# Layer 1's gathered corners are weighed by ScalarE instead of VectorE, and GpSimd's gathers wait for less

## The chip, the cores and the metric

The kernel runs on all eight cores of one Trainium2 chip, without exchange between them. A run's time is the device time of its slowest core in microseconds (us). Five engines of a core work side by side and meet through semaphores: TensorE (PE in the rows, its weight loads PEld), VectorE (DVE), ScalarE (ACT), GpSimd (POOL) and SyncE (SP), which here only issues DMAs. GpSimd issues the gathers, which are DMAs too.

## The reference

Input x is (2, 32, 64, 64). Two layers, each added to its input, each on group-normalized x (one channel a group):

- Layer 0: a 3x3 convolution gives offsets for 4 sampling points and 4 logits a pixel; bilinear samples at those points are mixed by the softmax of the logits; then a 1x1 convolution, batch normalization and GELU.
- Layer 1: a deformable 3x3 convolution. A 3x3 convolution gives for each pixel and each of 9 taps an offset (two numbers) and a mask. Each tap reads the image bilinearly at its shifted place, that is from four corners with four weights, times the sigmoid of the mask; the 9 x 32 samples are contracted with `w_conv` to 32 channels.

What the change touches is layer 1's bilinear sum for three of the nine taps: sample = sum over four corners of weight(corner) x pixel(corner).

## The kernel before, in words

A core owns a quarter of one image: 16 rows of 64 pixels for layer 1, in NG1 = 2 groups of 512 pixels, each of TT = 4 tiles of 128 pixels, eight tiles in all. Layer 0 fills the first 115 us or so; its end (batch normalization, GELU) and the preparation of layer 1 run to about 137 us, layer 1's loop from there to about 184 us. The engines' orders are written out by hand in `build`, one program for each engine.

**Two ways of sampling.** In layer 1 the first GT = 3 taps are gathered and the other six are computed densely.

- *Gathered taps.* A table in memory holds for each place its four corner pixels (4 x 32 channels = 128 numbers). VectorE makes indices (`indices`, signal `index`) and weights (`corner_weights`, into `wgt`). GpSimd (`fetch1`, line 528) issues three gathers a tile, each 128 rows of 128 numbers, into `got1`; ahead of a tile's first gather it waits until all three of the tile before have landed. VectorE's `weigh_corners` (line 1495) multiplies the tile's 128x384 numbers by their weights in one instruction, into one of two buffers `prod`, and signals `used`. TensorE's `turn_corners` (line 1077) transposes and sums the four corners into PSUM.
- *Dense taps.* The six other taps are three pairs. For tile t and pair k TensorE's `interpolate` (line 1050) makes 11 candidate rows for two taps in one of two PSUM buffers (`ps_pair`, `ps_later`); VectorE's `weigh_pair_of_rows` (line 1366) multiplies them by row weights (`rhat`); after three pairs two additions (line 1379) halve the rows, and TensorE's `turn_rows` (lines 1063 and 1066) transposes and sums the rest. Interpolation n waits until product n-2 has been read, as there are two buffers.

**The loop.** For tile t TensorE does, in this order: interpolation 0 of tile t+1, a spreading matmul for the next group (`spread_columns`, line 1031) or a part of the earlier group's last convolution (line 1094), interpolation 1 of t+1, in the first group's second tile a further spreading matmul, `turn_rows` of t, interpolation 2 of t+1, `turn_corners` of t. VectorE (`apply_weights`) does product 0 of t+1, `weigh_corners` of t, products 1 and 2 of t+1, the two additions, and in the first group after tiles 0, 1 and 2 one step of the second group's places (coordinates, indices, corner weights, row weights). In tile 4 it also checks once how far the offsets reach (`top_offset`).

**ScalarE** in this stage: the convolution's copy (`copy_conv`, line 607), two sigmoids (line 686), for each spreading matmul an Abs and a Relu (`column_weights`, lines 708 and 710), for each tile the copy of the finished samples out of PSUM (`copy_samples`, line 696) and for each group the copy of the result (`copy_out`, line 703). Each spreading matmul waits for the Abs of the one before, as they share a PSUM bank. A sample copy frees the bank for `turn_rows` two tiles on.

In layer 0 ScalarE has five activations in a row, with a per-partition bias, for each slice of window weights (line 632, `exps0`).

Of the kernel before, what the change touches and what calls it, by code (L numbers as in the profile page):

```python
# [4 lines left out]
ALU = mybir.AluOpType  # L5
ACT = mybir.ActivationFunctionType
# [107 lines left out]
def build(nc, x, conv_x, win_x, table_own, table_other, early, middle, later, columns, out):  # L114
    with ExitStack() as ctx:
# [6 lines left out]
        def sem(name):  # L122
            return ctx.enter_context(nc.semaphore(name))
# [185 lines left out]
        hat_in = sem("hat_in")  # L309
        arrived = [[sem(f"arrived{l}{t}") for t in range(TT)] for l in range(1 + NG1)]  # L310
# [25 lines left out]
        v_added = sem("v_added")  # L336
        v_turned = sem("v_turned")
# [180 lines left out]
        def _(pool):  # L518
# [30 lines left out]
            def layer1():  # L549
# [4 lines left out]
                def fetch1(g):  # L554

                    pool.wait_ge(index, g + 1)
                    for t in range(TT):
                        if g == 0:
                            pool.wait_ge(used, t + 1)
                            pool.sem_inc(slot_taken, 1)  # L560
                        if t or g:
                            pool.wait_ge(arrived[1 + g][t - 1] if t else arrived[g][TT - 1], 16 * GT)
                        gather(table1, GT, g, t, arrived[1 + g][t], got1[g])
# [20 lines left out]
        def _(act):  # L584
# [89 lines left out]
            def layer1():  # L674
# [25 lines left out]
                def copy_out(g, u, bank=ps_o):  # L700

                    act.wait_ge(out_mm, g + 1)
                    nc.scalar.activation(fin[:, u, :], bank[:, 0:P], ACT.Copy).then_inc(out_copied, 1)
# [15 lines left out]
                for n in range(SPREADS):  # L719
                    column_weights(0, 0, n)  # L720
                copy_conv(NS + 1, 1, conv_raw, conv_sb, NS)
                sigmoids(1, 1)
                def group(g, u, more):

                    if more:
                        column_weights(g + 1, 1 - u, 0)
                    copy_samples(g, u, 0)
                    if more:
                        for k in range(1, SPREADS):
                            column_weights(g + 1, 1 - u, k)  # L730
                    copy_samples(g, u, 1)
                    copy_samples(g, u, 2)
                    if g:
                        copy_out(g - 1, 1 - u)
                    copy_samples(g, u, 3)

                for g in range(NG1):
                    group(g, g % 2, g + 1 < NG1)
# [460 lines left out]
        def _(dve):  # L1199
# [9 lines left out]
            def link(ins):  # L1209

                dve.wait_ge(chain[0], mark(ins))
# [99 lines left out]
            def corner_weights(l, slot, n, on, taps=None):  # L1311
# [10 lines left out]
                else:  # L1322
# [5 lines left out]
                link(nc.vector.tensor_tensor(wgt[:, slot, 0:4 * N].rearrange(corners, y=2, x=2),  # L1328
                                             fr[:, 0:N, :].unsqueeze(3).broadcast_to([P, N, 2, 2]),
                                             fr[:, N:2 * N, :].unsqueeze(2).broadcast_to([P, N, 2, 2]), ALU.mult))  # L1330
# [160 lines left out]

            def weigh_corners(g, t, u):

                dve.wait_ge(arrived[1 + g][t], 16 * GT)
                nc.vector.tensor_tensor(
                    prod[:, t % 2, 0:GT * P].rearrange("p (k s c) -> p s k c", k=CORNERS, c=C),
                    got1[g][t].rearrange("p (s k c) -> p s k c", s=GT, c=C),
                    wgt[:, u, 4 * GT * t:4 * GT * (t + 1)].rearrange("p (s k) -> p s k", s=GT).unsqueeze(3).broadcast_to(
                        [P, GT, CORNERS, C]), ALU.mult).then_inc(used, 1)
# [91 lines left out]
            def layer1():  # L1591
# [90 lines left out]
                def apply_weights(tile):  # L1682
# [5 lines left out]
                    if tile >= 2:  # L1688
                        dve.wait_ge(trans, tile - 1)
                    weigh_corners(g, t, u)  # L1690
# [176 lines left out]
```

## Time and profile before

| what | value |
|---|---|
| runs | 191.97, 195.00 and 195.38 us, median 195.0 |
| the profiled execution | 189.28 us; span of its slowest core, core 0, 187.5 us |
| spans of the eight cores | 185.5 to 187.5 us |
| busy on core 0, of its span | TensorE 80%, VectorE 76%, ScalarE 24%, GpSimd 16% |
| chain that ended last | TensorE 50%, VectorE 34%, DMA 6%, issue 4%, ScalarE 3% |

The span goes from the first to the last instruction of a core. A row of the order of time has the start and the duration of an instruction, or of equal ones that follow each other (x8); in brackets stands how long its engine was idle before it and what it waited for. A matmul in full precision shows as two passes, so the four matmuls of an interpolation are x8. An instruction's duration can overlap the next one's on the same engine, so what it takes from the engine's time is the distance between two starts, its pitch.

### The profile page before, as it was taken

To read this page: it belongs to the slowest core of one execution; us is meant where nothing else is said; L and a number is where in the kernel's file an instruction comes from. 1 tells how busy PE (TensorE), PEld (TensorE's weight loads), DVE (VectorE), ACT (ScalarE), POOL (GpSimd) and SP (SyncE) were. 2 spreads that over 40 slices of the span, in tenths; PEclk is the share of its full clock that TensorE was granted. 3 is DMA by queue.
4 is the path that set the end of the run, shared out by engine and by line. 5 is a ranking of instruction groups with operands and counts; after the bars stand their busy time and mean duration, and the time that the engine had idled before them with its cause. 6 is when DMAs were issued, how large, how long until landed. Compare 5 with 4: busy or idle time off the path is not lost.

```text
span 187.5 us, 3153 instructions; the slowest of 8 cores (185.5 to 187.5 us)
## 1 busy us (share of the span) xinstructions
PE 149.9 (80%) x1280; PEld 96.5 (52%) x1281; DVE 142.4 (76%) x242; ACT 45.9 (24%) x93; POOL 29.2 (16%) x34
## 2 busy tenths in 40 slices
PE   7237865964899967999679996899969997698962
PEld 2131455653666856658579772357525343344551
DVE  0523999999988999589999914665859889997850
ACT  3005240600112610136101133434542331111020
POOL 2000000040000000000000001010256654454600
PEclk9999997999999996999969998559999999999999
DMA  5999999991000000000000000004311111111100
GB/s 156 246 305 299 361 334 321 337 332 71 0 0 3 0 0 0 3 2 4 0 3 0 0 3 2 0 0 139 99 42 44 30 33 37 31 42 42 49 16 21
DMA packets 6618, 15.97 MB, mean 85 GB/s; under 512 B 821, under 2 KB 3382, under 8 KB 6471
## 3 DMA queue, kind: packets, MB, share of 16 engines
q1 hardware_dynamic: 5543, 13.81, 22.9%
q0 software_dynamic: 768, 1.57, 2.8%
q10 hardware_dynamic: 288, 0.35, 0.8%
q8 instruction: 11, 0.18, 0.4%
q14 instruction: 8, 0.07, 0.1%
HBM read 14.49 MB, written 1.23 MB: 84 GB/s over the span
## 4 chain that ended last, share of the span: by engine, by line
PE 50%; DVE 34%; DMA 6%; issue 4%; ACT 3%; SPq 0%; POOL 0%; DVEq 0%
PE ps_x L931 17%; DVE wprod L1478 14%; DMA xc<-in_conv_x 6%; PE ps_pair L1050 4%; PE ps_pair L895 4%; PE ps_later L1050 4%; DVE vprod L1453 4%; PE ps_raw L1031 3%; PE ps_x L1063 3%; DVE vprod L1458 2%; DVE vprod L1366 2%; PE ps_later L794 2%; DVE vlast L1366 1%; PE ps_raw L809 1%; PE ps_x L1077 1%
## 5 line engine op out<-in xcount | busy, mean ns | idle before, releaser
L931 PE MATMUL ps_x<-early,wprod 128*128 128x128 f32 (+1 forms) x448 | 58.6, 289 | 14.6 <-DVE wprod L1478 14.3
L931 PEld LDWEIGHTS ps_x<-early,wprod 128*128 128x128 f32 (+1 forms) x448 | 51.8, 143 | 24.0 <-issue 11.6
L1478 DVE TENSOR_TENSOR wprod<-win,wwgt 128x1600 f32<-128x1600 f32 x32 | 57.2, 1819 | 0.2
L643 ACT ACTIVATE ysumT<-ps_x 128x512 f32<-128x512 f32 x16 | 9.5, 596 | 53.3 <-PE ps_x L931 53.3
L522 POOL TENSOR_TENSOR aff<-mv,power 128x1 f32<-128x1 f32 x4 | 3.7, 934 | 117.2 <-DVE mv L1229 117.2
L528 POOL DMA_INDIRECT got<-table,idx x12 | 12.3, 1025 | 20.0 <-DMA table<-xc 12.0
L528 POOL DMA_INDIRECT win<-table,idx x12 | 11.8, 984 | 10.0 <-DMA win<-table,idx 5.3
L895 PE MATMUL ps_pair<-xc,wscaled 128*32 128x512 f32 (+1 forms) x96 | 12.4, 613 | 0.6 <-DMA xc<-in_conv_x 0.6
L1050 PE MATMUL ps_pair<-win 64*64 64x352 f32 x96 | 9.8, 479 | 2.8 <-DVE vprod L1366 1.4
L1050 PE MATMUL ps_later<-win 64*64 64x352 f32 x96 | 9.8, 479 | 1.4 <-DVE vprod L1366 1.4
L1063 PE MATMUL ps_x<-early,vprod 128*128 128x128 f32 x48 | 6.9, 280 | 2.7 <-DVE vlast L1379 1.6
L1366 DVE TENSOR_TENSOR vprod<-ps_pair,rhat 128x704 f32<-128x704 f32 x8 | 7.1, 884 | 2.6 <-PE ps_pair L1050 1.7
L1063 PEld LDWEIGHTS ps_x<-early,vprod 128*128 128x128 f32 x48 | 5.2, 140 | 6.5 <-DVE vprod L1379 2.5
L1366 DVE TENSOR_TENSOR vprod<-ps_later,rhat 128x704 f32<-128x704 f32 x8 | 7.1, 887 | 1.3 <-PE ps_pair L1050 1.3
L1513 DVE BATCH_NORM_STATS2 stats<-raw_ahead 128x6 f32<-128x512 f32 x6 | 3.9, 686 | 4.6 <-DMA raw_ahead<-in_x 4.6
L1453 DVE TENSOR_TENSOR vprod<-vprod 128x1600 f32<-128x1600 f32 (+1 forms) x4 | 6.9, 1718 | 0.0
L1379 DVE TENSOR_TENSOR vprod<-vprod 128x640 f32<-128x640 f32 x8 | 6.6, 825 | 0.3
L1031 PE MATMUL ps_raw<-conv_out,later 128*128 128x512 f32 x12 | 6.8, 644 | 0.0
L632 ACT ACTIVATE vprod<-vprod,early 128x128 f32<-128x128 f32 (+1 forms) x20 | 6.7, 497 | 0.3
L1050 PEld LDWEIGHTS ps_pair<-win 64*64 64x64 f32 x96 | 2.5, 131 | 7.4 <-DVE vprod L1366 2.7
L696 ACT ACTIVATE xc<-ps_x 128x384 f32<-128x384 f32 x4 | 2.0, 490 | 16.6 <-PE ps_x L1077 16.6
L1077 PEld LDWEIGHTS ps_x<-early,prod 128*96 128x96 f32 x32 | 3.2, 126 | 3.8 <-issue 2.7
(178 smaller groups left out, 182.6 us busy)
## 6 DMA issues: line engine op xcount, KB each, us to landing
win<-in_win_x SPq DMA_DIRECT2D x6, 640.0 KB, 16.7
xc<-in_conv_x SPq DMA_DIRECT2D x1, 2112.0 KB, 18.6
win<-in_win_x SPq DMA_DIRECT2D x6, 320.0 KB, 18.7
xc<-in_conv_x SPq DMA_DIRECT2D x1, 1280.0 KB, 11.1
later<-in_later SPq DMA_DIRECT2D x2, 622.0 KB, 22.9
xc<-in_conv_x SPq DMA_DIRECT2D x1, 768.0 KB, 14.6
raw_ahead<-in_x SPq DMA_DIRECT2D x1, 516.0 KB, 15.9
table<-xc SPq DMA_DIRECT2D x1, 468.0 KB
```

Of the source, the lines that this page charges most:

```text
L528: pool.indirect_dma_start(into[t][:, s * P:(s + 1) * P], None, tab, bass.IndirectOffsetOnAxis(ap=idx[:, slot, k:k + 1], axis=0),).then_inc ...
L632: nc.scalar.activation(hat[:, 0:2 * n, s], rel[:, 0:2 * n], ACT.Abs, bias=step[:, SIDE - 1 - s:SIDE - s]).then_inc(hat_abs, 1)
L643: nc.scalar.activation(ysumT[:, c % SUMS, :], sum_bank[c % 2], ACT.Copy).then_inc(ysumT_copied, 1)
L895: last = nc.tensor.matmul(conv_bank[m][32 * j:32 * (j + 1), i0 * P:i1 * P], wscaled[0:P, b, dy, :], rows, start=(dy == 0), stop=(dy == 2))
L931: last = nc.tensor.matmul(sum_bank[c % 2][0:m, t * P:(t + 1) * P], wprod[r % WPRODS][:, at + a:at + a + m], idn[:], start=(q == 0), stop=( ...
L1031: last = nc.tensor.matmul(ps_raw[:, :], spr[:, k, :], conv_out[g % 2][:], start=True, stop=True)
L1050: nc.tensor.matmul(ps_dense[n % 2][W * r:W * (r + 1), h * GPIX:h * GPIX + WROWS * C], chat[g % 2][W * h:W * (h + 1), pair, t * P + W * r:t ...
L1063: nc.tensor.matmul(bank[:, P:2 * P], vprod[:, t % 2, r, :], idn[:], start=(r == 0), stop=(r == HALF - 1), is_transpose=True)
L1366: nc.vector.tensor_tensor(dst, ps_dense[n % 2][:].rearrange("p (d n) -> p d n", d=2)[:, :, 0:WROWS * C].rearrange("p d (w c) -> p d w c", ...
L1379: nc.vector.tensor_tensor(rows[:, t % 2, 0:half, :], rows[:, t % 2, 0:half, :], rows[:, t % 2, HALF:WROWS, :], ALU.add).then_inc(v_added, 1)
L1453: made["hats"] = mark(nc.vector.tensor_tensor(square, side[:, N:2 * N, :].unsqueeze(3).broadcast_to([P, N, SIDE, SIDE]), side[:, 0:N, :].u ...
L1478: nc.vector.tensor_tensor(wprod[r % WPRODS].rearrange("p (k n c) -> p k n c", k=PAIR, c=C), taps, wwgt[:, m % 2, w:w + PAIR * WIN].rearran ...
```

## The change

ScalarE gets the gathered corners' products. The one VectorE instruction of a tile (three taps, four corners, 32 channels) becomes twelve ScalarE activations of 128x32, each a Copy with the corner's weight as per-partition scale. ScalarE's order is written out anew: the products of tile 0 stand ahead of the second sigmoid, those of tile t+1 ahead of the sample copy of tile t. The two first taps' products can start when two of the tile's gathers have landed; the third's wait for the third. The buffer `prod` is still used in turns, so ScalarE waits for `turn_corners` of two tiles before. VectorE tells by a new semaphore `corner_weights_in` when a group's weights are ready, and no longer has the products in its loop. GpSimd's first two gathers of a tile count on a new semaphore `most_arrived`, the third on `arrived`; ahead of the next tile it waits for `most_arrived` alone.

```diff
+        most_arrived = [[sem(f"most_arrived{l}{t}") for t in range(TT)] for l in range(NG1)]
+        corner_weights_in = sem("corner_weights_in")
 # gpsimd, fetch1
                         if t or g:
-                            pool.wait_ge(arrived[1 + g][t - 1] if t else arrived[g][TT - 1], 16 * GT)
-                        gather(table1, GT, g, t, arrived[1 + g][t], got1[g])
+                            pool.wait_ge(most_arrived[g][t - 1] if t else most_arrived[g - 1][TT - 1], 16 * (GT - 1))
+                        for s in range(GT):
+                            done = most_arrived[g][t] if s < GT - 1 else arrived[1 + g][t]
+                            pool.indirect_dma_start(got1[g][t][:, s * P:(s + 1) * P], None, table1,
+                                                    bass.IndirectOffsetOnAxis(ap=idx[:, g, t * GT + s:t * GT + s + 1], axis=0),
+                                                    ).then_inc(done, 16)
 # scalar
+                def weigh_corners(tile):
+                    if tile >= NG1 * TT:
+                        return
+                    g, t = tile // TT, tile % TT
+                    act.wait_ge(corner_weights_in, g + 1)
+                    if tile >= 2:
+                        act.wait_ge(trans, tile - 1)
+                    act.wait_ge(most_arrived[g][t], 16 * (GT - 1))
+                    for s in range(GT):
+                        if s == GT - 1:
+                            act.wait_ge(arrived[1 + g][t], 16)
+                        for k in range(CORNERS):
+                            a, z, w = (k * GT + s) * C, (s * CORNERS + k) * C, 4 * GT * t + CORNERS * s + k
+                            last = nc.scalar.activation(prod[:, t % 2, a:a + C], got1[g][t][:, z:z + C], ACT.Copy,
+                                                        scale=wgt[:, g, w:w + 1])
+                    last.then_inc(used, 1)
                 copy_conv(NS + 1, 1, conv_raw, conv_sb, NS)
+                weigh_corners(0)
                 sigmoids(1, 1)
-                def group(g, u, more):
+                for g in range(NG1):
+                    u, more = g % 2, g + 1 < NG1
                     if more:
                         column_weights(g + 1, 1 - u, 0)
+                    weigh_corners(g * TT + 1)
                     copy_samples(g, u, 0)
                     if more:
-                        for k in range(1, SPREADS):
-                            column_weights(g + 1, 1 - u, k)
+                        for n in range(1, SPREADS):
+                            column_weights(g + 1, 1 - u, n)
+                    weigh_corners(g * TT + 2)
                     copy_samples(g, u, 1)
+                    weigh_corners(g * TT + 3)
                     copy_samples(g, u, 2)
                     if g:
                         copy_out(g - 1, 1 - u)
+                    weigh_corners(g * TT + 4)
                     copy_samples(g, u, 3)
 # vector, corner_weights
+                if l == 1 and taps is None:
+                    ins.then_inc(corner_weights_in, 1)
+                else:
+                    link(ins)
 # vector: weigh_corners(g, t, u) and its call
-            def weigh_corners(g, t, u):
-                dve.wait_ge(arrived[1 + g][t], 16 * GT)
...
-                    if tile >= 2:
-                        dve.wait_ge(trans, tile - 1)
-                    weigh_corners(g, t, u)
```

## Rows read from the trace of the kernel before

**Rows 1.** Stage table, core 0: window, length, busy us (instructions) of each engine, clock, DMA.

```profile
141.50:152.00 10.50, 10.50 (x78) 4.67 (x78) 8.98 (x20) 4.35 (x8) 5.70 (x6) 1.00 0.13 39
152.00:162.00 10.00, 7.18 (x70) 3.68 (x69) 9.58 (x20) 0.98 (x2) 5.46 (x6) 1.00 0.13 39
```

**Rows 2.** Order of time, VectorE, core 0: start us, us, instruction, [idle before <- releaser].

```profile
152.08 0.89 DVE L1366 TENSOR_TENSOR vlast<-ps_pair,rhat 128x704 f32<-128x704 f32 x1 [0.77 <-PE ps_pair L1050]
...
155.88 0.55 DVE L1495 TENSOR_TENSOR prod<-got,wgt 128x384 f32<-128x384 f32 x1
156.35 0.88 DVE L1366 TENSOR_TENSOR vprod<-ps_pair,rhat 128x704 f32<-128x704 f32 x1
157.15 0.88 DVE L1366 TENSOR_TENSOR vlast<-ps_later,rhat 128x704 f32<-128x704 f32 x1
...
163.09 0.88 DVE L1366 TENSOR_TENSOR vlast<-ps_pair,rhat 128x704 f32<-128x704 f32 x1
...
172.32 0.89 DVE L1366 TENSOR_TENSOR vprod<-ps_later,rhat 128x704 f32<-128x704 f32 x1 [1.27 <-PE ps_pair L1050]
...
177.44 0.89 DVE L1366 TENSOR_TENSOR vprod<-ps_pair,rhat 128x704 f32<-128x704 f32 x1 [0.86 <-PE ps_later L1050]
```

**Rows 3.** Order of time, TensorE, core 0.

```profile
149.07 1.12 PE L1031 MATMUL ps_raw<-conv_out,later 128*128 128x512 f32 x2
...
151.11 0.82 PE L1050 MATMUL ps_pair<-win 64*64 64x352 f32 x8
...
156.02 0.82 PE L1050 MATMUL ps_later<-win 64*64 64x352 f32 x8 [0.53 <-DVE vprod L1366]
...
161.96 0.82 PE L1050 MATMUL ps_pair<-win 64*64 64x352 f32 x8 [1.42 <-DVE vprod L1366]
...
165.29 0.87 PE L1063 MATMUL ps_x<-early,vprod 128*128 128x128 f32 x6 [0.24 <-issue]
...
180.45 0.88 PE L1063 MATMUL ps_x<-early,vprod 128*128 128x128 f32 x6 [1.57 <-DVE vlast L1379]
```

**Rows 4.** Stage table, core 5, the last part of its loop.

```profile
163.00:180.40 17.40, 16.38 (x179) 8.86 (x180) 16.39 (x26) 2.14 (x5) 9.05 (x9) 1.00 0.14 39
```

**Rows 5.** Order of time, TensorE, core 5: I 4.2 and turn_rows 7.

```profile
162.88 0.82 PE L1050 MATMUL ps_pair<-win 64*64 64x352 f32 x8 [1.41 <-DVE vprod L1366]
...
179.58 0.87 PE L1063 MATMUL ps_x<-early,vprod 128*128 128x128 f32 x6 [0.78 <-DVE vlast L1379]
```

**Rows 6.** Order of time, ScalarE, core 0: layer 0, then layer 1.

```profile
16.74 1.20 ACT L632 ACTIVATE got<-got,early 128x32 f32<-128x32 f32 x5
...
139.74 0.69 ACT L607 ACTIVATE conv_out<-ps_raw,later 123x512 f32<-123x512 f32 x1 [2.53 <-PE ps_raw L858]
143.23 0.23 ACT L686 ACTIVATE mod<-coord 128x36 f32<-128x36 f32 x1 [2.80 <-DVE coord L1272]
143.40 0.60 ACT L708 ACTIVATE win<-ps_raw 128x512 f32<-128x512 f32 x1
...
148.42 0.60 ACT L708 ACTIVATE win<-ps_raw 128x512 f32<-128x512 f32 x1 [1.32 <-PE ps_raw L1031]
```

**Rows 7.** Groups by shape, ScalarE, core 0: count, busy us, mean ns, idle before.

```profile
L710 ACT ACTIVATE win<-win 128x512 f32<-128x512 f32 x6 | 3.8, 631 | 0.2
...
L696 ACT ACTIVATE win<-ps_x 128x384 f32<-128x384 f32 x4 | 2.0, 490 | 12.9 <-PE ps_x L1077 12.9
...
L632 ACT ACTIVATE got<-got,early 128x32 f32<-128x32 f32 x5 | 1.2, 341 | 0.0
```

**Rows 8.** Order of time, GpSimd, core 0: issues of gathers.

```profile
136.41 0.94 POOL L528 DMA_INDIRECT got<-table,idx  x1 [0.30 <-issue]
...
140.32 0.94 POOL L528 DMA_INDIRECT got<-table,idx  x1 [1.72 <-DMA got<-table,idx]
```

**Rows 9.** Order of time, VectorE, core 6: the corner products of the last tile.

```profile
179.53 0.56 DVE L1495 TENSOR_TENSOR prod<-win,wgt 128x384 f32<-128x384 f32 x1 [0.91 <-DMA win<-table,idx]
```

**Rows 10.** Spans and clocks of the cores.

```profile
core 5: 186.7 us, clock 0.936
```

More of the change, by code:

```diff
@@ L734, in group @@
                         copy_out(g - 1, 1 - u)
+                    weigh_corners(g * TT + 4)
                     copy_samples(g, u, 3)
-                for g in range(NG1):
-                    group(g, g % 2, g + 1 < NG1)
                 copy_out(NG1 - 1, 1, ps_raw)
@@ L1327, in corner_weights @@
                 corners = "p (n x y) -> p n y x" if l else "p (n y x) -> p n y x"
-                link(nc.vector.tensor_tensor(wgt[:, slot, 0:4 * N].rearrange(corners, y=2, x=2),
-                                             fr[:, 0:N, :].unsqueeze(3).broadcast_to([P, N, 2, 2]),
-                                             fr[:, N:2 * N, :].unsqueeze(2).broadcast_to([P, N, 2, 2]), ALU.mult))
+                ins = nc.vector.tensor_tensor(wgt[:, slot, 0:4 * N].rearrange(corners, y=2, x=2),
+                                              fr[:, 0:N, :].unsqueeze(3).broadcast_to([P, N, 2, 2]),
+                                              fr[:, N:2 * N, :].unsqueeze(2).broadcast_to([P, N, 2, 2]), ALU.mult)
+                if l == 1 and taps is None:
+                    ins.then_inc(corner_weights_in, 1)
+                else:
+                    link(ins)
             def row_weights(u):
@@ L1490, in weigh @@
                     ALU.mult).then_inc(done, 1)
-            def weigh_corners(g, t, u):
-                dve.wait_ge(arrived[1 + g][t], 16 * GT)
[L1495 to L1499, printed above, removed]
             def y_statistics(n):
```

## The prediction, written before the changed kernel ran

> **What bounds the kernel now.** The change touches only layer 1's loop over eight tiles, so I read that stage alone. The table by stage comes first [rows 1]: up to 152.0 us TensorE is busy in all 10.50 us of 10.50. From 152 to 162 VectorE is busy in 9.58 of 10.00 and TensorE in 7.18. ScalarE has 4.35 us in the first stretch and 0.98 in the second, so there is room on it, but less of it early. The order of time on the two engines says where the bound passes from one to the other: the product at 152.08 still waits 0.77 us for TensorE [rows 2], and at 161.96 TensorE has stood 1.42 us for VectorE [rows 3]. The chain of waits turns at the same two places.
>
> I write I t.k for interpolation k of tile t (line 1050), D t.k for its product with the row weights (line 1366), W t for the corner products of tile t (line 1495, to go to ScalarE). D t.k needs I t.k; I two interpolations later needs D t.k; TensorE's turn_rows of t needs the additions behind D t.2.
>
> Core 0 is the slowest, and its last part is not typical. VectorE stands 1.27 us ahead of D 6.1 and 0.86 us ahead of D 7.1 [rows 2], though the interpolations that these need were over. Core 5 has neither gap: in its last 17.40 us TensorE is busy for 16.38 [rows 4]. From I 4.2 to turn_rows 7 core 0 takes 180.45 - 161.96 = 18.49 us [rows 3], core 5 takes 179.58 - 162.88 = 16.70 [rows 5]; the difference, 1.79 us, is what the two gaps cost core 0. No row names their cause.
>
> **The change part by part.**
>
> *VectorE loses eight W.* W 2 starts at 155.88 and D 3.1 at 156.35 [rows 2]: 0.47 us of pitch each, 3.8 us for eight. That is the ceiling. What of it reaches the end, walked through core 0:
> - Tiles 0 and 1 (to 152): TensorE is full [rows 1], so an earlier D only waits for its I. Worth nothing.
> - Tile 3's products: D 3.1 moves from 156.35 to 155.88. D 3.2 then waits for I 3.2, which runs 156.02 to 156.84 [rows 3]. D 2.2 started 0.15 us after I 2.2's end (151.11 + 0.82 = 151.93 against 152.08) [rows 2, 3], so D 3.2 starts at 156.99 instead of 157.15 [rows 2]: 0.16 us, not 0.47. The additions, the row weights, D 4.0 and I 4.2 follow, I 4.2 at 161.80.
> - Tile 4: D 4.2 waits for I 4.2: 161.80 + 0.82 + 0.15 = 162.77 instead of 163.09 [rows 2], 0.32 us. Turn_rows 4 starts 165.29 - 163.09 = 2.20 us behind it [rows 2, 3], so at 164.97; its 0.24 us wait becomes about 0.1.
> - From there to I 7.2 TensorE runs without a gap on a core like 5: its 1.02 us outside the 16.38 are this 0.24 us wait and the 0.78 us ahead of turn_rows 7 [rows 4, 5]. Whatever VectorE saves now only makes it wait for TensorE. The end moves by 0.32 us.
>
> So of 3.8 us a core without the two gaps keeps **0.3**. On core 0 VectorE reaches D 6.1 and D 7.1 earlier than they are needed, so it can lose a part of such gaps without holding TensorE; core 0 gains between 0.3 (the gaps come back and are no fault of VectorE) and 0.3 + 1.8 = 2.1.
>
> *ScalarE gains 96 small products.* No row has a Copy with a per-partition scale of 128x32. Nearest: five Abs of 128x32, SBUF to SBUF, with a per-partition bias: 1.20 us for five at 0.341 each [rows 6, 7], a pitch of (1.20 - 0.341) / 4 = 0.215. Lower bound 0.17, the pitch of a 128x36 Sigmoid without such an operand (143.23 to 143.40) [rows 6]; upper bound 0.341, no overlap at all. I take 0.215, same shape and same kind of operand: 12 x 0.215 + 0.13 = 2.7 us a tile, against 0.55 on VectorE [rows 2]. It counts only if ScalarE gets late:
> - W 0 starts behind the convolution copy at 139.74 + 0.69 = 140.43 [rows 6], when tile 0's data is there (140.32) [rows 8], and ends at 143.1; the second Sigmoid waits for VectorE until 143.23 [rows 6]. Hidden by that wait, with 0.1 to spare.
> - W 1 starts behind the first column weight, 143.40 + 0.60 + 0.63 = 144.65 [rows 6, 7], ends at 147.4; then a sample copy, 0.49 [rows 7], to 147.9. The next Abs is due at 148.42 [rows 6]: 0.5 us to spare. Behind it stands TensorE's third spreading matmul, 149.07 [rows 3], which waits for that Abs. **This is the tightest place.**
> - W 2 starts behind the third column weight, 149.07 + 1.12 + 0.60 + 0.63 = 151.4, and ends by 154.2; TensorE wants it at the turn_corners behind I 3.2, at 156.84 [rows 3, 7]. From W 3 on ScalarE has 2.7 + 0.5 us of work in tiles of more than 4 us. Over 2 us to spare.
> - The sample copies stand behind the next tile's W, up to 0.8 us later than now; turn_rows two tiles on is the first to need them, several us later. Nothing.
>
> The multiplications become five times as dear by moving, and the Trainium skill (ScalarE: Activation LUTs, Rules for kernel authors) says to put multiplications on VectorE and not on ScalarE. By that rule ScalarE would become the late engine; that is the slower rival below. The trace agrees on the price, 2.7 against 0.55, and shows ScalarE idle for most of this stage.
>
> *GpSimd waits for two of three.* The second gather's issue ends at 136.41 + 0.94 = 137.35; the next tile's first starts at 140.32, after 1.72 us of waiting for data, so the third's ends at 138.60 [rows 8]. The second is 1.25 us ahead of it, so the wait shrinks to about 0.5 and a tile's turn by 1.2 us, from 3 x 1.25 + 1.7 = 5.4 to 4.2. The same 24 gathers go out; behind the waiting one stand only further gathers. The second group's indices, on which the fifth tile also waits, are made ahead of D 2.0, and that turn would begin at 140.32 - 1.2 + 3 x 4.2 = 151.7, so they are no wait. Who waits for the data? On core 0 no W, as VectorE never stood for a gather; on core 6 the last W alone, for 0.91 us [rows 9]. Worth 0 here, but it is the cover that would be missing if the rest ran earlier.
>
> *Edits worth nothing:* the corner weights signal a semaphore of their own in place of one step of VectorE's chain (0.02 us); nine more semaphores and a longer ScalarE program, bounded by 0 and 1.3 us (the longest unexplained gap of an engine) [rows 2], taken as 0, as no row shows ScalarE standing for its program here.
>
> **Sum.** Core 5, at 186.7 us [rows 10], becomes the slowest at 186.4 if core 0's gaps are absorbed; if they are not, core 0 stays it at 187.2. Between 0.3 and 1.1 us off 187.5; I take 0.9, as VectorE's new idle time stands just where the gaps were. The profiled execution took 189.28 us, so 188.4. The runs shown have a median of 195.0, 3% above it, and spread from 191.97 to 195.38; 0.9 off 195.0 is **194.1 us**.
>
> **Rivals.**
> - *ScalarE becomes the bound (slower).* Place: between 140.43 and 148.42 it must fit two W and 0.17 + 0.60 + 0.63 + 0.49 of other work, which leaves 6.1 us, so it decides from 0.243 us a product on (24 x 0.243 + 0.26). Above that TensorE's third spreading is late by 24 times the excess, and D 2.2, from which VectorE's full stretch hangs, with it. At 0.30 that is 1.4 us less the 0.3 gained, +1.1: 196.1; at 0.341 it is 2.35 - 0.3: 197.0. For it: the margin is 13% of a price taken from another function. Against: the row of that very shape. Chance 0.17.
> - *VectorE sets the end everywhere.* All eight pitches count: 195.0 - 3.8 = 191.2. For it: its 9.58 us of 10. Against: TensorE's unbroken stretches on both sides. 0.07.
> - *Nothing reaches the end.* The gaps of core 0 come back in full, or the earlier data and products are for nobody: 194.7 to 195. For it: no row ties those gaps to VectorE's load. 0.20.
> - Forecast: 0.56.
>
> **How the numbers follow.** The forecast and the third rival lie in 193.9 to 195. The lower end, 191.0, is the lowest run, 191.97, less 0.9, which also takes in the second rival; the upper end, 196.9, takes in the slower rival nearly to its top price. Two per cent is 3.9 us, about what a measurement of this kernel can tell from no change: only the second rival with luck, or a price beyond 0.341, gets there. Faster 0.06, same 0.87, slower 0.07.
>
> **What the new profile would show.** Right: no corner products on VectorE; D 3.2 to D 7.2 each idle for TensorE; TensorE without a gap from turn_rows 4 to I 7.2; ScalarE's twelve in 2.6 to 2.8 us; gathers every 4.2 us. Wrong: TensorE's third spreading matmul standing for ScalarE's Abs (the slower rival); turn_corners standing for ScalarE; VectorE still without idle time in tiles 3 to 6 (the second); waits ahead of D 6.1 or D 7.1 as long as now with TensorE idle (the third).

## The result, and the profile after

The changed kernel takes **207.99 us** (median of 6 runs, 206.88 to 211.29) against 192.65 us for the kernel before (6 runs beside it, 190.31 to 195.38): a ratio of **1.083, 95% interval 1.072 to 1.094**. The forecast was 194.1 us, between 191.0 and 196.9. Ratios with an interval leave out runs that are marked as slow, with one die over 1% behind the other at a lower granted clock; where only medians or spreads stand, they are over all runs.

The view to open first is the span of each core. The changed kernel's profiled execution took 207.02 us.

```profile
core 0: 187.2 us, clock 0.916
...
core 5: 205.0 us, clock 0.924
...
die 0 (median of its cores): 186.0 us, clock 0.916
die 1 (median of its cores): 203.5 us, clock 0.906
```

One kernel, two results. Die 0 (cores 0 to 3) is at 186.0 us, where it was at 186.7 before; die 1 (cores 4 to 7) is 17 us later. All six runs show it so.

**Core 0, where the forecast can be read.** VectorE's order of time, from the product of tile 3 that the walk through core 0 began with (D is now line 1396, I line 1076, W line 741):

```profile
157.48 0.89 DVE L1396 TENSOR_TENSOR vlast<-ps_later,rhat 128x704 f32<-128x704 f32 x1 [0.23 <-PE ps_later L1076]
...
163.82 0.89 DVE L1396 TENSOR_TENSOR vlast<-ps_pair,rhat 128x704 f32<-128x704 f32 x1 [0.73 <-PE ps_pair L1076]
...
168.75 0.89 DVE L1396 TENSOR_TENSOR vlast<-ps_later,rhat 128x704 f32<-128x704 f32 x1 [0.40 <-PE ps_later L1076]
...
173.29 0.89 DVE L1396 TENSOR_TENSOR vlast<-ps_pair,rhat 128x704 f32<-128x704 f32 x1 [0.79 <-PE ps_pair L1076]
...
177.82 0.89 DVE L1396 TENSOR_TENSOR vlast<-ps_later,rhat 128x704 f32<-128x704 f32 x1 [0.79 <-PE ps_later L1076]
```

These are D 3.2 to D 7.2, each idle for TensorE, and no gap ahead of D 6.1 and D 7.1 as in [rows 2]. ScalarE's order of time on the same core has W 1:

```profile
145.12 2.63 ACT L741 ACTIVATE prod<-got,wgt 128x32 f32<-128x32 f32 x12
```

Twelve products take 2.63 us. GpSimd begins the first three tiles at 135.40, 139.63 and 144.00, 4.2 and 4.4 us apart, against 5.5 and 6.2 in the kernel before (134.81, 140.32 and 146.51).

**Core 5, where the time went.** TensorE's order of time: matmuls after matmuls, and then nothing for 6.53 and 9.43 us.

```profile
137.79 0.82 PE L1076 MATMUL ps_pair<-win 64*64 64x352 f32 x8
139.94 1.07 PE L893 MATMUL ps_o<-later,conv_out 128*128 128x27 f32 x8 [1.33 <-issue]
140.95 0.82 PE L1076 MATMUL ps_later<-win 64*64 64x352 f32 x8
...
152.18 1.45 PE L1076 MATMUL ps_later<-win 64*64 64x352 f32 x8 [6.53 <-DVE vprod L1396]
...
161.47 0.82 PE L1076 MATMUL ps_later<-win 64*64 64x352 f32 x8
...
175.11 1.45 PE L1076 MATMUL ps_later<-win 64*64 64x352 f32 x8 [9.43 <-DVE vprod L1396]
```

TensorE waits for VectorE there. VectorE's order of time says whom it waits for:

```profile
142.24 0.89 DVE L1396 TENSOR_TENSOR vlast<-ps_pair,rhat 128x704 f32<-128x704 f32 x1 [3.66 <-PE ps_later L1076]
...
146.68 0.18 DVE L1289 TENSOR_REDUCE off<-ps_o 128x1 f32<-128x24 f32 x1 [2.29 <-remote]
...
151.23 0.89 DVE L1396 TENSOR_TENSOR vprod<-ps_later,rhat 128x704 f32<-128x704 f32 x1 [3.77 <-remote]
...
174.17 0.89 DVE L1396 TENSOR_TENSOR vprod<-ps_later,rhat 128x704 f32<-128x704 f32 x1 [8.82 <-remote]
```

Put the two fences side by side. D 0.2 needs I 0.2, which ended at 137.79 + 0.82 = 138.61, and starts at 142.24: 3.6 us late. The offsets' reduction needs the matmuls that ended at 141.01 and starts at 146.68: 5.7 us. D 1.0 needs I 1.0, over at 141.77, and starts at 151.23: 9.5 us. D 3.0 needs I 3.0, over at 162.29, and starts at 174.17: **11.9 us**. The instruction that is waited for is long over, TensorE itself has gone on to later ones, and VectorE does nothing. The profile finds no releaser near the start and prints "remote". ScalarE shows the same at 151.20, for a spreading matmul that ended at 142.83. Signals the other way are prompt: TensorE starts 0.06 us after the end of the product that it waited for (151.23 + 0.89 = 152.12, then 152.18), and 0.05 us after ScalarE's convolution copy (over at 139.89, then 139.94). In these rows only what TensorE signals is late. (The ends of matmuls are modelled in these profiles. What the rows fix is that TensorE had started later instructions, I 1.1 at 143.18 and turn_rows 0 at 144.44.) The chain of waits has no better name for it:

```profile
144.39 2.27 another core or an unknown queue
...
147.46 3.68 another core or an unknown queue
...
165.34 8.73 another core or an unknown queue
```

Together 14.7 of the 18.3 us that core 5 lost against [rows 10]. A part of the rest comes with it: the granted clock of TensorE is 0.81 in core 5's stretch 152 to 174, a mixture of its 2.4 and 1.2 GHz, where the kernel before has 1.00 in the same stretch, and after a stand the eight passes of an interpolation take 1.45 us and not 0.82.

GpSimd's order of time on core 5 gives the clue:

```profile
144.12 1.09 POOL L567 DMA_INDIRECT got<-table,idx  x1 [0.27 <-issue]
...
148.04 0.94 POOL L567 DMA_INDIRECT got<-table,idx  x1 [0.27 <-issue]
157.13 0.94 POOL L567 DMA_INDIRECT win<-table,idx  x1 [8.14 <-DVE idx L1325]
...
171.64 0.94 POOL L567 DMA_INDIRECT win<-table,idx  x1 [0.27 <-issue]
```

A gather lands some 2.5 us after its start (an estimate from a chain further down, which has 2.40 and 2.54). The third ones of tiles 2, 3 and 7 then land at 146.6, 150.5 and 174.1, and three of the late signals above came through at 146.68, 151.23 and 174.17; the one at 142.24 came ahead of the landing nearest to it (142.6, of the gather at 140.07). Between 151.3 and 158, when hardly a gather is in flight, and after 174.2 nothing is marked so.

### The profile page after: what moved, and what is told of

The parts are those of the page before. It is cut to its first block, busy times and chain, and to the rows that moved or that the text cites. A ratio compares the mean times of both kernels' runs of the same rounds, so it can differ in the third digit from the quotient of the medians.

```text
span 205.1 us, 3243 instructions; the slowest of 8 cores (185.7 to 205.1 us)
## 1 busy us (share of the span) xinstructions
PE 152.9 (75%) x1281; PEld 97.0 (47%) x1281; DVE 138.8 (68%) x234; ACT 66.3 (32%) x189; POOL 28.0 (14%) x34
## 4 chain that ended last, share of the span: by engine, by line
PE 47%; DVE 32%; another core or an unknown queue 7%; DMA 6%; issue 3%; ACT 3%; SPq 0%; POOL 0%; DVEq 0%
PE ps_x L957 17%; DVE wprod L1508 11%; DMA xc<-in_conv_x 6%; PE ps_later L1076 4%; PE ps_pair L921 4%; DVE vprod L1483 3%; PE ps_pair L1076 3%; PE ps_raw L1057 3%; DVE vlast L1396 2%; PE ps_x L1089 2%; DVE vprod L1396 2%; DVE vprod L1409 2%; PE ps_x L1103 2%; PE ps_later L820 2%
## 5 line engine op out<-in xcount | busy, mean ns | idle before, releaser
L957 PE MATMUL ps_x<-early,wprod 128*128 128x128 f32 (+1 forms) x448 | 58.1, 288 | 12.4 <-DVE wprod L1508 12.3
L1076 PE MATMUL ps_later<-win 64*64 64x352 f32 x96 | 11.0, 534 | 13.7 <-DVE vprod L1396 13.7
L921 PE MATMUL ps_pair<-xc,wscaled 128*32 128x512 f32 (+1 forms) x96 | 14.9, 728 | 1.4 <-DMA xc<-in_conv_x 1.4
L1076 PE MATMUL ps_pair<-win 64*64 64x352 f32 x96 | 11.1, 535 | 5.3 <-DVE vlast L1396 2.6
L567 POOL DMA_INDIRECT got<-table,idx x12 | 11.6, 966 | 15.5 <-DMA table<-xc 11.4
L567 POOL DMA_INDIRECT win<-table,idx x12 | 11.3, 942 | 12.2 <-DVE idx L1325 8.0
L1076 PEld LDWEIGHTS ps_later<-win 64*64 64x64 f32 x96 | 3.0, 148 | 17.2 <-DVE vprod L1396 14.2
L741 ACT ACTIVATE prod<-win,wgt 128x32 f32<-128x32 f32 x48 | 10.6, 309 | 0.0
L741 ACT ACTIVATE prod<-got,wgt 128x32 f32<-128x32 f32 x48 | 10.6, 308 | 0.0
L1396 DVE TENSOR_TENSOR vlast<-ps_pair,rhat 128x704 f32<-128x704 f32 x4 | 3.6, 890 | 8.3 <-PE ps_later L1076 7.3
## 6 DMA issues: line engine op xcount, KB each, us to landing
xc<-in_conv_x SPq DMA_DIRECT2D x1, 1280.0 KB, 11.8
```

The costliest lines, as they stand in the source:

```text
L567: pool.indirect_dma_start(got1[g][t][:, s * P:(s + 1) * P], None, table1, bass.IndirectOffsetOnAxis(ap=idx[:, g, t * GT + s:t * GT + s + 1 ...
L741: last = nc.scalar.activation(prod[:, t % 2, a:a + C], got1[g][t][:, z:z + C], ACT.Copy, scale=wgt[:, g, w:w + 1])
L921: last = nc.tensor.matmul(conv_bank[m][32 * j:32 * (j + 1), i0 * P:i1 * P], wscaled[0:P, b, dy, :], rows, start=(dy == 0), stop=(dy == 2))
L957: last = nc.tensor.matmul(sum_bank[c % 2][0:m, t * P:(t + 1) * P], wprod[r % WPRODS][:, at + a:at + a + m], idn[:], start=(q == 0), stop=( ...
L1076: nc.tensor.matmul(ps_dense[n % 2][W * r:W * (r + 1), h * GPIX:h * GPIX + WROWS * C], chat[g % 2][W * h:W * (h + 1), pair, t * P + W * r:t ...
L1396: nc.vector.tensor_tensor(dst, ps_dense[n % 2][:].rearrange("p (d n) -> p d n", d=2)[:, :, 0:WROWS * C].rearrange("p d (w c) -> p d w c", ...
```

## The experiments

Two theories stood at first. **A**: gathers of one tile that overlap the next tile's hold back TensorE's signals. **B**: ScalarE's part does it. e1 and e2 each make one half of the change.

**e1_scalar_only** and **e2_pool_only**: in e1 GpSimd waits for all three gathers; in e2 VectorE weighs as before, and GpSimd waits for two of three.

```diff
 # e1, against the changed kernel
                             pool.wait_ge(most_arrived[...], 16 * (GT - 1))
+                            pool.wait_ge(arrived[1 + g][t - 1] if t else arrived[g][TT - 1], 16)
 # e2, against the kernel before
-                            pool.wait_ge(arrived[...], 16 * GT)
+                            pool.wait_ge(most_arrived[...], 16 * (GT - 1))
```

> The changed kernel, but GpSimd again waits for all three gathers of a tile ahead of the next tile's first; ScalarE still weighs, and all new semaphores are still there. Theory A (the overlap of one tile's last gather with the next tile's first makes TensorE's signals late on cores 4 to 7): the long waits of VectorE and ScalarE for TensorE go, the eight spans lie within 2 us of each other at 185 to 187 us, ratio to the kernel before 0.99 to 1.00. Theory B (ScalarE's 96 small products, or the new numbering of the semaphores, are the cause): cores 4 to 7 stay at 196 to 205 us, ratio near 1.08.

> The kernel before, VectorE weighing as before, but GpSimd waits for two of a tile's three gathers ahead of the next tile's (VectorE waits for all three). Theory A: cores 4 to 7 get the long waits, spans of 195 us or more there, ratio 1.05 to 1.09. Theory B: no core longer than 188 us, ratio 0.995 to 1.005.

Measured: e1 195.41 us (median of 4), e2 **205.39** (median of 4), the kernel before 193.26 beside them. In e1 all eight cores lie between 188.7 and 194.2 us, and no product of VectorE starts more than 1.4 us after the end of what it needs (core 1, at 175.05). In e2 one die has the loss, and VectorE on its core 3 stands as on core 5 of the changed kernel. The spans of the dies in e2:

```profile
die 0 (median of its cores): 199.1 us, clock 0.918
die 1 (median of its cores): 184.8 us, clock 0.925
```

VectorE's order of time on its core 3:

```profile
167.83 0.89 DVE L1371 TENSOR_TENSOR vprod<-ps_later,rhat 128x704 f32<-128x704 f32 x1 [3.11 <-remote]
175.12 0.89 DVE L1371 TENSOR_TENSOR vprod<-ps_pair,rhat 128x704 f32<-128x704 f32 x1 [5.93 <-remote]
```

GpSimd's half alone brings the loss, ScalarE's half does not; B falls. The long die is die 0 here, and not cores 4 to 7 as expected. And e1 misses the expected 0.99 to 1.00: its four runs lie between 194.01 and 196.01 us, those of the kernel before between 188.93 and 194.26. That asked for runs of its own (below).

**e3_swapped_images**: the changed kernel with the two images handed to the other die.

```diff
-    own_b, own_q = core // Q, core % Q
+    own_b, own_q = 1 - core // Q, core % Q
```

> The changed kernel with the two images exchanged: cores 0 to 3 now work on image 1, cores 4 to 7 on image 0. If the data (the places that are gathered) make the difference between the dies, cores 0 to 3 are now at 196 to 205 us and cores 4 to 7 at 186. If it is the cores' place on the chip, cores 4 to 7 stay at 196 to 205 us.

Measured: 210.24 us (median of 3), die 0 at 203.9 and die 1 at 185.5 us in the profiled run. By the letter of the expectation, cores 0 to 3 long, the data would make the difference. But e2 and e4 (next) ran on this same chip with the images in place, and die 0 is the long one there too: the long die stays where it is, so the data don't choose it. In this study it was die 0 in every run with overlap on two chips and die 1 on a third; in the six runs of the changed kernel above it was die 1.

**e4_no_wait_between_tiles**: the changed kernel without GpSimd's wait for the tile before. It still waits for each group's indices.

```diff
                         if t or g:
-                            pool.wait_ge(most_arrived[...], 16 * (GT - 1))
```

> The changed kernel, but GpSimd does not wait between the tiles of a group at all; the twelve gathers of a group go out one behind the other. If TensorE's signals are held until no gather is under way, the long waits on cores 4 to 7 last until the twelfth gather of each group has landed, some 17 us after its first, and the span is that of the changed kernel or up to 3 us less, as a group's gathers end earlier. If each overlap of two tiles costs by itself, there is no more of it than in the changed kernel, but each is longer, and the span grows to 208 us or more.

Measured: 208.28 us (median of 3). VectorE, core 3, order of time:

```profile
150.04 0.89 DVE L1394 TENSOR_TENSOR vlast<-ps_pair,rhat 128x704 f32<-128x704 f32 x1 [12.38 <-remote]
174.09 0.89 DVE L1394 TENSOR_TENSOR vprod<-ps_pair,rhat 128x704 f32<-128x704 f32 x1 [6.42 <-remote]
```

The first of these is the longest stand of VectorE in any run. Twelve gathers went out without a pause ahead of it, the last at 145.97, so that it landed near 148.5; the stand ends 1.5 us later. The total is that of the changed kernel.

**e6_two_waits**, **e7_overlap_group_1**, **e8_one_in_flight**: VectorE weighs in all three. e6 counts a tile's gathers on two semaphores and waits for both; e7 does so but overlaps inside group 1; e8 has one gather in flight at a time.

```diff
 # e6, against e2
+                            pool.wait_ge(arrived[1 + g][t - 1] if t else arrived[g][TT - 1], 16)
 # e7, against e2
+                            if not (g and t):
+                                pool.wait_ge(arrived[1 + g][t - 1] if t else arrived[g][TT - 1], 16)
 # e8, against the kernel before
                         for s in range(GT):
+                            if s:
+                                pool.wait_ge(arrived[1 + g][t], 16 * s)
                             pool.indirect_dma_start(...).then_inc(arrived[1 + g][t], 16)
```

> The kernel before, VectorE weighing, with a tile's gathers counted on two semaphores and GpSimd waiting for both, so for all three. Theory S (a second wait costs GpSimd): GpSimd stands 2.2 us and more ahead of a tile, and the time rises by up to 1%. Theory P: GpSimd stands 1.7 us as before, the time 0.997 to 1.003 of the kernel before. Theory A (TensorE's signals come late only where one tile's gathers overlap the next's) wants no late signal of more than 1.5 us on any core under either.

> As e6_two_waits, but inside sampling group 1 (its tiles 1 to 3) GpSimd waits for two of a tile's three gathers. Theory A (the signals of TensorE are held while gathers overlap): on the cores of one die VectorE stands 2 to 9 us for TensorE instructions that are long over, all of it after group 1's second tile is issued (from about 160 us), none in group 0; the time rises by about half of the 12 us that the two groups cost together, some 198 to 203 us. Rival T (the overlap in any place shifts the cores of a die against each other, and the loss comes from that): late signals in group 0 as well, or the whole loss.

> The kernel before, with GpSimd waiting for each gather before it issues the next: never two in flight on a core. Theory A: the small stands of VectorE for TensorE instructions that are over (0.9 and 1.3 us in the kernel before) go too, none over 0.5 us; but a tile's gathers take three landings in turn, about 3 x 2.7 us = 8 us against 4.7, so VectorE then stands for data ahead of the corner products of each tile, and the time rises by up to 2 x 4 x 3 us, to 200 to 215 us, with the two dies alike. Rival: the signals come late with one gather in flight as well (a gather in flight at all holds them): stands of 2 us and more for TensorE on one die, ending at landings.

Measured: e6 195.72 us (median of 5), e7 **197.58** (2 runs, just under the expected 198 to 203), e8 215.77 (1 run), the kernel before 192.65. In e6 nothing is later than 0.5 us on VectorE; one sample copy of ScalarE is 1.7 us late (core 1, at 168.54), just over the 1.5 expected at most. Its five runs, 194.93 to 196.13 us against 189.40 to 193.50 for the kernel before, lost more than the 1% expected of a second wait. In e7 the dies are at 194.7 and 183.4 us, and VectorE's late signals (core 3) all fall behind 160 us:

```profile
168.11 0.89 DVE L1373 TENSOR_TENSOR vprod<-ps_later,rhat 128x704 f32<-128x704 f32 x1 [2.52 <-remote]
174.03 0.28 DVE L1686 TENSOR_REDUCE off_top<-ps_raw 1x1 f32<-1x128 f32 x1 [4.57 <-remote]
```

Late signals follow the overlap in time: none in group 0 of the same kernel. In e8 no stand of any core is marked "remote", and every product of VectorE starts within 0.4 us of the end of what it needs. VectorE stands for gathers instead (core 0: 19.5 + 8.7 us over seven tiles), which could hide a late signal; but ScalarE's sample copies tell the same, all 64 of them starting 0.03 or 0.04 us after the corner turn that they wait for. So the small late signals go as well when one gather is in flight, at a price of 23 us that nobody wants.

The small ones are on the same die as the large ones. Measure from the later of two ends, that of the interpolation and that of VectorE's instruction before, to the start of the product. With three gathers between two waits for the last of them the longest is 1.39 us in e1 (core 1), 0.75 in e5 (cores 1 and 3), 0.50 in e6 (core 1) and 1.16 in e9 (core 6): on die 0, 0, 0 and 1, which are the long dies of the overlapping kernels on those chips. On the other die of each none is over 0.4 us. In the kernel before cores 0 to 3 have them, up to 1.27 us, and cores 4 to 7 do not. VectorE's order of time, the kernel before on core 1 (D 7.1; I 7.1 is over at 173.39), then e9 on core 6 (D 6.2; I 6.2 is over at 173.44):

```profile
175.24 0.89 DVE L1366 TENSOR_TENSOR vprod<-ps_pair,rhat 128x704 f32<-128x704 f32 x1 [0.84 <-remote]
```

```profile
174.60 0.89 DVE L1396 TENSOR_TENSOR vlast<-ps_pair,rhat 128x704 f32<-128x704 f32 x1 [1.46 <-PE ps_pair L1076]
```

**e11_one_core_a_die** and **e12_two_cores_a_die**: does a core suffer from its own gathers, or from its die's? A flag in each core's input lets GpSimd of some cores go on after two of three; the others wait as in e6.

```diff
+            relaxed = pool.value_load(relax_flag[0:1, 0:1])
...
+                with pool.If(relaxed):
+                    for g in range(NG1):
+                        fetch1(g, False)
+                with pool.Else():
+                    for g in range(NG1):
+                        fetch1(g, True)
```

> e6_two_waits (VectorE weighs, GpSimd waits for all three over two semaphores), where a flag of each core's own input lets GpSimd on cores 0 and 4 go on after two of three. Theory O (a core's own overlapping gathers hold its own TensorE's signals): on one die that one core stands 2 us and more for TensorE and ends at 197 to 207 us, all other cores at 187 to 194 us. Theory J (the gathers of a die's cores together hold the signals of all of them): no core over 195 us, as one core's overlap is too little, or all four of one die alike at 190 to 200 us.

> As e11_one_core_a_die with cores 0, 1, 4 and 5 let go on. Theory O: two cores of one die at 197 to 207 us, the rest at 187 to 194 us. Theory J: the four cores of one die alike, longer than in e11_one_core_a_die and shorter than the 195 to 207 us of e2_pool_only; the two strict ones stand for TensorE as long as the others.

Measured: 199.55 and 203.03 us (1 run each). Spans of the cores in e11, and then in e12:

```profile
core 0: 187.2 us, clock 0.897
core 1: 193.5 us, clock 0.892
...
core 4: 197.7 us, clock 0.922
core 5: 192.5 us, clock 0.909
```

```profile
core 0: 183.5 us, clock 0.933
core 1: 185.7 us, clock 0.908
core 2: 192.8 us, clock 0.891
...
core 4: 191.9 us, clock 0.929
core 5: 201.2 us, clock 0.896
core 6: 189.1 us, clock 0.928
```

In e11 VectorE of core 4 stands for late signals five times (4.87 us at 168.97 the longest); no other core of either die has one. In e12 cores 4 and 5 have them and no other core, cores 0 and 1 with the same overlap included. So in these two runs it is a core's own gathers. Core 4 of e12 missed the expected 197 to 207: it has one stand on VectorE that is marked so, of 4.11 us, and ends at 191.9. On the other die the cores that overlap are ahead of those that don't, by 2.4 to 9.3 us.

**What holds ScalarE's half.** e1 was slower than the kernel before without a signal more than 1.4 us late. **e5_scalar_plain** takes the second semaphore out as well, **e9_third_gather_alone** keeps it but waits on GpSimd for the third gather only.

```diff
 # e5, against the changed kernel
-                            pool.wait_ge(most_arrived[...], 16 * (GT - 1))
+                            pool.wait_ge(arrived[...], 16 * GT)
-                        for s in range(GT): ...
+                        gather(table1, GT, g, t, arrived[1 + g][t], got1[g])
 # scalar
-                    act.wait_ge(most_arrived[g][t], 16 * (GT - 1))
+                    act.wait_ge(arrived[1 + g][t], 16 * GT)
 # e9, against the changed kernel
-                            pool.wait_ge(most_arrived[...], 16 * (GT - 1))
+                            pool.wait_ge(arrived[1 + g][t - 1] if t else arrived[g][TT - 1], 16)
```

> ScalarE's half of the change in its plainest form: GpSimd issues and waits as in the kernel before, one semaphore a tile, and ScalarE waits for all three gathers ahead of its twelve products. Theory S (the 195.4 us of e1 against 193.3 came from its second wait on GpSimd): no late TensorE signals, GpSimd stands about 1.7 us ahead of a tile as before, every core at 186 to 190 us, the ratio 0.995 to 1.00. Theory P (ScalarE's products themselves cost it: they wait for the data in an engine that also copies the turned corners, and TensorE's corner turns come late): the ratio 1.005 to 1.015, with TensorE standing 1 us or more at a late turn_corners of ps_turned for ScalarE's prod, and no difference at GpSimd.

> The changed kernel, but GpSimd's one wait ahead of a tile is for the third gather of the tile before instead of for the first two: the tiles don't overlap, ScalarE still starts eight of its twelve products when two gathers are there. Theory S (two waits in sequence on GpSimd cost it 0.5 us a tile, as in e1 and e6, against the 1.7 us of one): GpSimd stands 1.7 to 1.9 us ahead of a tile, no late TensorE signal of more than 1.5 us, ScalarE ends a tile's products about 1 us after the third landing instead of the 2.7 us of e5_scalar_plain, and the time is 1 to 2 us below that kernel's, 190 to 192 us, 0.985 to 0.998 of the kernel before. Rival (the split over two semaphores costs it, with one wait too): GpSimd stands 2.2 us and more, 194 to 196 us.

Measured: e5 192.60 us (4 runs), 1.012 of the kernel before with an interval of 0.999 to 1.026, which does not tell it from no change; e9 190.90 us (10 runs, 189.79 to 192.34), **0.9965 with an interval of 0.991 to 1.002**. GpSimd's waits on core 0, summed (total us, times, longest), in e6, then e9:

```profile
POOL win L567 <- DMA win<-table,idx: 8.5, 3, 3.5
POOL got L567 <- DMA got<-table,idx: 7.7, 3, 3.2
```

```profile
POOL got L567 <- DMA got<-table,idx: 6.3, 3, 2.5
POOL win L567 <- DMA win<-table,idx: 5.5, 3, 1.9
```

16.2 us for six waits against 11.8: two waits in sequence cost GpSimd 0.7 us a tile more than one. e1, which differs from e9 by the second wait alone, has 15.9 for the same six. In e5, which waits once, they are 11.2, and the gathers' chain sets the end there. Its chain of waits, core 0, the last part:

```profile
166.85 2.40 DMA win<-table,idx
...
177.82 2.54 DMA win<-table,idx
180.47 2.66 ACT prod L734 x12
183.18 1.09 PE ps_x L1096 x4
```

ScalarE stands for gathers ahead of six of its eight tiles in e5:

```profile
ACT prod L734 <- DMA win<-table,idx: 10.8, 4, 3.0
ACT prod L734 <- DMA got<-table,idx: 3.7, 2, 1.9
```

14.5 us in all; in the changed kernel's core 0 ScalarE stands for no gather. TensorE stands once for the products, 1.8 us. These are the signs of theory P, and the ratio lies in its range and not in that of S. In e9 the products no longer wait for the third landing: the last tile's third gather goes out at 177.82 in both, and ScalarE starts at 180.47 in e5 and at 179.12 in e9. The gathers still set core 0's end in e9, but its last products begin 1.35 us sooner. That is the version to keep: 8% under the changed kernel by the medians, and not told from the kernel before.

**e10_overlap_every_second**: the changed kernel, with the overlap of two tiles at a time.

```diff
+                            if t % 2:
                                 pool.wait_ge(most_arrived[g][t - 1], 16 * (GT - 1))
+                            else:
+                                pool.wait_ge(arrived[1 + g][t - 1] if t else arrived[g][TT - 1], 16)
```

> The changed kernel, with GpSimd's wait for two of three ahead of the tiles 1 and 3 of a group and for the third gather ahead of tiles 0 and 2. Theory A (a backlog of TensorE's signals grows while gathers overlap and clears when they don't): stands of 1.5 to 4 us for TensorE instructions that are over, on one die, none as long as the 9 us of the changed kernel; that die at 190 to 197 us, the time 195 to 202 us. Rival (any overlap holds the signals until the group's last gather): stands of 5 us and more and 204 us or above. Rival (the gathers' chain is the bound of e5 and e9, and half the overlap is free): both dies alike, under 191 us.

Measured: 193.92 us (2 runs), 1.016 of the kernel before, 1.010 to 1.022. That is below the expected 195 to 202, while the long die is where it was expected. The spans of the dies:

```profile
die 0 (median of its cores): 182.9 us, clock 0.925
die 1 (median of its cores): 190.0 us, clock 0.943
```

The longest stand of VectorE on core 7 that is marked so:

```profile
161.08 0.89 DVE L1399 TENSOR_TENSOR vlast<-ps_later,rhat 128x704 f32<-128x704 f32 x1 [3.57 <-remote]
```

Six gathers in a row delay signals by less than twelve do, and after GpSimd's wait for the third gather, which ends at 142.71, no product on this core is late until 157. In this profile die 0 is 3.2 us ahead of e9's (186.1) and die 1 is 2.6 us behind it (187.4); in the second run die 0 gains only a few tenths (185.9).

## Why the prediction was wrong, step by step

- **The step that failed** is the part on GpSimd, "Worth 0 here". It asked who waits for the data and found nobody, and priced the overlap by that alone. What it can cost, TensorE's signals 3.6 to 11.9 us late on one die, was no term and no rival. e2 has that half by itself: 205.39 against 193.26 us, 12 of the changed kernel's 15 us; e7 moves it to group 1 and e11 to one core. The bounds of the range went wrong with it: they took in only prices that a wait for data or for ScalarE could have.
- **A row that could have warned.** The text says of core 0's gaps ahead of D 6.1 and D 7.1 that the interpolations were over and "No row names their cause" [rows 2]. The forecast counted on VectorE's spare time to absorb them. They look like the late signals in small: core 1 has them marked "remote", only cores 0 to 3 have them, the kernels with three gathers have them on the die that suffers, and the run with one gather in flight has none. That they are the same is likely and not proven: which chip that profile is from is not known, and e8 is a single run.
- **ScalarE's price** was right: 0.215 us forecast, and 2.63 us for twelve with a mean of 0.309 gives (2.63 - 0.309) / 11 = 0.211. So was its cover: W 1 ends at 147.75 where 147.4 was forecast, and on core 0 TensorE is busy in 10.50 of 10.50 us to 152.0 as before [rows 1]. The first rival, ScalarE as the bound, falls.
- **VectorE's share** was right where no signal is late: D 3.2 to D 7.2 idle for TensorE, TensorE without a gap from I 4.2 to D 7.2. Counted from I 0.0, D 4.2 comes after 25.50 us on core 3 against 25.78 on core 5 of the kernel before, 0.28 earlier where 0.32 was forecast, and turn_rows 7 after 41.09 against 41.35: 0.26. On cores 0 to 2 another 1.1 us goes to the granted clock, which the forecast had no term for: it is 0.57 on core 0 from 162 to 166, I 4.2 takes 1.35 us there, and turn_rows 7 comes after 42.21. In the kernel before cores 1 and 2 lose it at the same place (I 4.2 takes 1.45 us). So the 0.7 us by which die 0 ends earlier is not this saving alone, and that it lies within the forecast's 0.3 to 1.1 is in part luck. Core 0's two gaps are gone; whether VectorE's spare time absorbed them or this die has none on this chip is open. The second rival falls. The third, that nothing reaches the end, has the sign wrong for the kernel as a whole.
- **GpSimd's pitch** was right on core 0: 4.2, 4.4 and 4.1 us in the first group. The group's indices were no wait there (ahead of the fifth tile it stands 1.05 us, for a gather); on core 5 they were 8.14 us late, behind the late signals.
- **"The cover that would be missing if the rest ran earlier"** was the text's own remark on the gathers, and it decided more than it was given: with the old wait ScalarE's products, which take 2.7 us from the data where VectorE's took 0.55, turn the gathers into the bound (e5, e1). The text treated the two halves as separate sums.

The Trainium skill (DMA: Bandwidth & Descriptors, Rules for kernel authors) says to issue a DMA early and to wait for it late, behind compute. On one die the profiled execution of e10 agrees, 182.9 us against 186.1 in e9, and its second run hardly does (185.9); on the other die both show the opposite, 190.0 and 190.1 against 187.4.

## What to carry over

Where a change puts more gathers in flight, look beyond who waits for their data: compare, on every core, the end of each TensorE instruction with the start of what it releases, and keep a pause between runs of gathers until that gap is seen to stay small. A wait that looks like idle slack can be what lets other signals through. And where a consumer with a longer time per item replaces a short one, its supply has to come earlier by the difference, so cost both halves together.

## What the hardware showed

- **TensorE's signals can come microseconds late while its core's indirect gathers run on.** Longest stand of VectorE for such a signal, by the number of gathers issued between two waits for the last of them: 1 gather none over 0.4 us (e8); 3 gathers 0.50 in e6, 0.75 in e5, 1.16 in e9 and 1.39 in e1, 1.27 in the kernel before if its gaps are of this kind [rows 2]; 6 gathers 3.6 us (e10); 12 gathers 5.9 to 12.4 us (e2, e7, the changed kernel, e4). The other way nothing is late: on the long die of the changed kernel, e2 and e4 TensorE ends each of its stands of over 0.5 us in the loop within 0.3 us of the end of an instruction of VectorE or ScalarE. The Trainium skill (TensorE: Matmul & The Clock Gate, The cost: per-tile semaphore tail) says that increments by matmuls serialize, at 26.3 ns for each. The delays of 3.6 us and more are over a hundred times that, so that rule is not what these rows show.
- **Only one die of a chip shows it**, die 0 on two chips and die 1 on a third, the same for each kernel that ran on a chip. What that die has that the other lacks, and whether the matmul's result is in late, its increment leaves TensorE late or it is held on its way, stays open: no run here separates them.
- **Two waits in sequence on GpSimd cost 0.7 us a tile more than one** that waits for the later event (e6 and e1, 16.2 and 15.9 us for six, against e9, 11.8; core 0).
- TensorE's granted clock falls after its long stands: on core 5 of the changed kernel it is 0.61 from 152 to 158, after 6.53 us without work, and 0.50 from 174 to 180, after 9.43, where the lower of its two levels is half of the higher; the same eight passes take 1.45 us against 0.82. A short stand does not settle it: ahead of I 4.2 core 0 stands 1.42 us in the kernel before and keeps 1.00, and 1.46 in the changed kernel and falls to 0.57.
